# Layer 3 of a four-layer network: shared last chunks for pairs of experts, biases on GpSimd, gate and QR in full-array form

**Profiler page.** How to read it: one execution, slowest core, us unless ns; L and a number is a source line. 1 busy time by engine, 2 the same in 40 slices (tenths; PEclk the granted TensorE clock), 3 DMA queues, 4 the chain that set the end, 5 groups by cost and what they waited for, 6 DMA issues and landing times. The chain is left out here.

```text
span 1406.6 us, 36145 instructions
## 1 busy us (share of the span) xinstructions
PE 1305.7 (93%) x13352; PEld 1053.0 (75%) x13352; DVE 941.3 (67%) x2818; ACT 892.6 (63%) x1788; POOL 584.5 (42%) x670
## 2 busy tenths in 40 slices
PE   7988989989998998988999999899999999999998
PEld 4456767767777866677777777788888888888987
DVE  6679897888877646589777776865565655554331
ACT  3664776777766545576766767676665666665542
POOL 5666797898885321122424233332122221211110
PEclk9898999999998998999999999999999999999999
DMA  6331111111111101133222222121211111112100
GB/s 180 82 88 38 45 43 40 50 44 44 49 41 51 51 12 54 38 107 90 78 57 72 57 63 72 60 57 35 60 31 48 35 47 33 48 34 55 44 10 19
DMA packets 97925, 75.92 MB, mean 54 GB/s; under 512 B 25520, under 2 KB 83163, under 8 KB 97622
## 3 DMA queue, kind: packets, MB, share of 16 engines
q1 hardware_dynamic: 97750, 73.60, 18.6%
HBM read 43.04 MB, written 28.95 MB: 51 GB/s over the span
## 5 line engine op out<-in xcount | busy, mean ns | idle before, releaser
L1712 PE MATMUL p_B<-s_pC,s_H 128*128 128x144 f32 (+1 forms) x1920 | 252.6, 287 | 1.5 <-ACT s_H L1095 1.1
L1331 DVE TENSOR_REDUCE s_MX<-p_S 128x16 f32<-128x2048 f32 x96 | 219.1, 2283 | 46.8 <-PE p_S L1641 46.2
L1712 PEld LDWEIGHTS p_B<-s_pC,s_H 128*128 128x128 f32 (+1 forms) x1920 | 241.1, 190 | 5.3 <-ACT s_H L1095 1.6
L1048 ACT ACTIVATE s_Pm<-p_S 128x2048 f32<-128x2048 f32 x96 | 180.5, 1880 | 39.7 <-PE p_S L1655 39.2
L1095 ACT ACTIVATE s_H<-p_B,s_pC 128x512 f32<-128x512 f32 (+1 forms) x224 | 147.9, 687 | 83.8 <-PE p_B L1575 81.6
L912 POOL TENSOR_TENSOR s_s<-s_s,s_half 128x32 f32<-128x32 f32 x32 | 175.1, 5472 | 18.2 <-DVE s_s L1299 18.0
L908 POOL TENSOR_TENSOR s_OC<-s_OC,s_RB 72x256 f32<-72x256 f32 x96 | 72.2, 752 | 226.4 <-DMA s_RB<-sums 226.2
L1581 PE MATMUL p_B<-s_eye,s_QK 128*128 128x128 f32 x768 | 117.1, 284 | 3.2 <-DVE s_QT L1324 0.5
L916 POOL TENSOR_TENSOR s_X<-s_X,s_GA 128x144 f32<-128x144 f32 x96 | 47.9, 500 | 156.2 <-DVE s_GA L1350 154.0
L881 POOL TENSOR_SCALAR s_XHA<-s_X,s_MVA,s_VEA 128x48 f32<-128x48 f32 x96 | 55.4, 595 | 122.3 <-PE p_B L1615 121.7
L1581 PEld LDWEIGHTS p_B<-s_eye,s_QK 128*128 128x128 f32 x768 | 87.3, 143 | 19.0 <-issue 8.4
(11 more groups left out here) (317 smaller groups left out, 3074.0 us busy)
## 6 DMA issues: line engine op xcount, KB each, us to landing
heads<-s_OT SPq DMA_DIRECT2D x96, 256.0 KB, 2.3
s_GA<-gates SPq DMA_DIRECT2D x96, 72.0 KB, 3.0
s_GM<-gates SPq DMA_DIRECT2D x48, 144.0 KB, 3.2
s_OC<-heads SPq DMA_DIRECT2D x192, 36.0 KB
s_RB<-sums SPq DMA_DIRECT2D x192, 36.0 KB
s_QT<-s_MS SPq DMA_DIRECT2D x192, 8.0 KB
s_SG<-in_main SPq DMA_DIRECT2D x33, 72.0 KB, 2.4
out<-s_X SPq DMA_DIRECT2D x8, 288.0 KB, 3.2
```

The source lines that it names most:

```text
L1048: e.activation(Pm[n % 2][:, :], bank["s2", i][:, :], ACT.Exp, scale=SCALE).then_inc(SEM["ex"], 1)
L1331: e.tensor_reduce(MX[n % 2][:, :], bank["s1", i][:, :].rearrange("p (h k) -> p h k", h=NH), AX.X, ALU.max, negate=True).then_inc(SEM["mx"], 1)
L1712: ins = e.matmul(bk[:, 256 * i2:256 * i2 + C], H[k % 2][0:n, c, 128 * t:128 * t + 128], w2[l][0:n, 5 * x + c, :], start=(c == 0), stop=(c ...
```

**Timings so far.**

| | before |
|---|---|
| median of 3 runs | 1412.08 us (1411.99 to 1413.03) |
| the profiled execution | 1408.37 us, of which its span (first to last instruction) 1406.6 us |
| PE busy | 1305.7 us, 93% of the span |
| DVE, ACT, POOL busy | 941.3, 892.6, 584.5 us |
| granted TensorE clock | 0.971 |
| PE and POOL busy up to 486 us (layer 0, QR) | 435.3, 355.8 us |
| PE and POOL busy from 486 to 926 us (layers 1 and 2, start of 3) | 401.7, 138.6 us |
| PE and POOL busy from 926 us on (first gate to the end) | 468.8, 90.1 us |

**Reference program.**

```
U, _ = qr(P);  R = expm(A(cond));  z = x @ U
x = x + (z @ R - z) @ U.T                                  # layer 1
...
gate_logits = xf @ w_gate                                  # layer 3: 144 features to 4 experts
topk_logits, topk_idx = top_k(gate_logits, 2)
cw = sum(one_hot(topk_idx, 4) * softmax(topk_logits))      # one weight for each token and expert
hmid = gelu(einsum('tc,ech->eth', xf, w1) + b1)            # 576 hidden features for each expert
eo = einsum('eth,ehc->etc', hmid, w2) + b2
x = x + g_mlp * einsum('te,etc->tc', cw, eo)
```

**Modification.** Five things are changed.

1. **Shared last chunk.** In layer 3 the last 64 features of experts 0 and 1 are one chunk of 128, and those of 2 and 3 another. The even expert computes it ahead of its own four chunks, the odd one has only four. A group has 18 chunks instead of 20. Both experts' `dn` read all 128 rows of the shared chunk, against w2 with zeros in the other expert's half.
2. **Biases on POOL.** The 65th row with b2 is gone. A new step `bi` (m, hf) sums the four experts' biases, each times the token's weight, into MA on POOL: seven tensor_tensor of 128x288 one behind the other, each waiting for the one before. It waits for s_rw of its group and for the `de` of the group before. The first expert's `de` on DVE becomes an addition onto MA and waits for `bi`, and the routing's DVE instructions wait for an earlier group's `bi` and `de`.
3. **Gate.** `rt` is 16 split matmuls of four columns instead of eight plain ones; its weights are four more columns of WF. It now waits for the split tokens (`mxsl`), and the next group's split waits for it.
4. **Full array in the QR.** `qb` uses 128x128 of the array (zeros below), and the second matmul of `ru` 80 rows instead of 16.
5. **Costs and tables.** `Probe` has other costs (a change of the array's shape, SWITCH, is new), and all position tables have other numbers, so every engine's order is another one.

```diff
+def chunks(m, x):
+    return 4 if LAY[m // NG] == 3 and x % 2 else 5
...
-HOP = {"pe": 240, "act": 145, "dve": 130, "pool": 100, "sp": 60}
-LAND, LOAD, TURN = 2000, 1300, 60
+HOP = {"pe": 200, "act": 145, "dve": 115, "pool": 100, "sp": 60}
+LOAD, TURN, SWITCH, CLOCK = 1300, 20, 92, 1.02
...
         if e == "pe":
+            if p.tiling != tiling:
+                ns, tiling = ns + SWITCH, p.tiling
...
-EXPERT = {"up": (1.833, -1.922, 1.472), "ue": (0.273, -6.472, -0.107), "gm": (-2.945, 3.789, 4.115), "dn": (2.272, 4.306, 3.75),
-          "de": (3.727, -1.411, -1.839)}
+EXPERT = {"up": (1.195, -2.884, 1.336), "ue": (-4.57, -1.065, 9.708), "gm": (-11.006, 4.93, 5.584), "dn": (1.975, 5.113, 3.347),
+          "de": (3.951, 1.533, 6.263)}
...
+                elif stage == "bi":
+                    m, hf = i
+                    weight = lambda x: rw[:, m % 2, :].rearrange("p (b e) -> p b e", e=4)[:, 2 * hf:2 * hf + 2, x:x + 1].to_broadcast([128, 2, C])
+                    bias = lambda x: B2[:, x, :].unsqueeze(1).to_broadcast([128, 2, C])
+                    w.wait_ge(*at("rtv", m - 2 * NG, 1))
+                    w.wait_ge("d_pc3", 32)
+                    if m > 2 * NG:
+                        w.wait_ge(*at("de", HIDX[m - 1, 3], hf))
...
+                    step(e.tensor_tensor(MA[hf], bias(0), weight(0), ALU.mult))
+                    for x in range(1, 4):
+                        w.wait_ge("bq", count[0])
+                        step(e.tensor_tensor(TM[:], bias(x), weight(x), ALU.mult))
+                        w.wait_ge("bq", count[0])
+                        ins = e.tensor_tensor(MA[hf], MA[hf], TM[:], ALU.add)
...
                     w.wait_ge(*at("rt", m))
+                    if m >= 2:
+                        w.wait_ge(*at("bi", m - 2, 1))
+                        w.wait_ge(*at("de", HIDX[i[0] - 2, 3], 1))
...
+                        if x == 0:
+                            w.wait_ge(*at("bi", m - 2 * NG, hf))
                         w.wait_ge(*at("de", k - 1, hf))
...
-                            if x == 0:
-                                ins = e.tensor_scalar(MA[hf][:, i2, :], yv[:, i2, :], s, None, ALU.mult)
-                            else:
-                                ins = e.scalar_tensor_tensor(MA[hf][:, i2, :], yv[:, i2, :], s, MA[hf][:, i2, :], ALU.mult, ALU.add)
+                            ins = e.scalar_tensor_tensor(MA[hf][:, i2, :], yv[:, i2, :], s, MA[hf][:, i2, :], ALU.mult, ALU.add)
...
-                        e.matmul(bk[:, 4 * k:4 * k + 4], FM[0][:, c], wg1, start=True, stop=False)
-                        ins = e.matmul(bk[:, 4 * k:4 * k + 4], FM[1][0:16, c], wg2, start=False, stop=True)
+                        ins = mm_split(bk[:, 4 * k:4 * k + 4], XTM, WF[3], slice(128 * k, 128 * k + 128), slice(4 * FF, 4 * FF + 4), True)
...
-                            n = 128 if c < 4 else 65
-                            ins = e.matmul(bk[:, 256 * i2:256 * i2 + C], H[k % 2][0:n, c, 128 * t:128 * t + 128],
+                            n = 128 if c < 4 or l == 3 else 65
+                            hb = H[(x // 2 if l == 3 and c == 4 else k) % 2]
+                            ins = e.matmul(bk[:, 256 * i2:256 * i2 + C], hb[0:n, c, 128 * t:128 * t + 128],
...
-                    e.matmul(bk[:, :], U2[:, :], FM[1][0:16, :], start=False, stop=True).then_inc(SEM["ru"], 1)
+                    e.matmul(bk[:, :], U2[:, :], FM[1][:, :], start=False, stop=True).then_inc(SEM["ru"], 1)
...
-                    e.matmul(bk[0:64, 0:C - k], eye[0:64, k:k + 1].to_broadcast([64, 64]), T1[:, k:C], start=True, stop=True).then_inc(
+                    e.matmul(bk[:, 0:C - k], eye[:, k:k + 1].to_broadcast([128, 128]), TF[:, k:C], start=True, stop=True).then_inc(
```

More of the change, by code:

```diff
@@ L25 @@
 NE = {0: 1, 2: 1, 3: 4}
-FCOLS = {l: NE[l] * FF + 64 for l in LAY}
+FCOLS = {l: NE[l] * FF + (4 if l == 3 else 64) for l in LAY}
 NA = len(LAY) * B
@@ L106, in part @@
     def part(self, ns, table=None):
-        if self.name == "pe" and self.step not in self.parts:
-            ns += TURN
+        if self.name == "pe":
+            ns = CLOCK * (ns if self.step in self.parts else ns + TURN)
         p = Part(self.pending, ns, table)
@@ new lines @@
+STEP = {"mxt": (0.799, 1.034, 0.055), "up": (0.144, 0.892, 0.212), "dn": (1.724, 2.387, 0.381), "expert": (-2.54, 0.757, 0.882)}
+START = {"layer 2": 4.431, "layer 3": 5.104, "mlp": (2.6, 1.906, 3.842), "mlp last": (-1.183, 3.525, 3.937),
+         "mlp step": (4.101, 3.92, 1.331), "rot": 3.123, "rot step": 0.731, "qr": -0.152, "qr step": 0.5, "e1": -2.882,
+         "e1 step": 0.536, "e2": 3.665, "e3": -3.765, "e5": -1.232, "e6": 3.176, "sq": 7.21, "sq step": 1.439, "q1": 0.873,
+         "q2": -5.028, "switch": -3.373, "lend": -0.077, "mod 0": -0.323, "mod 2": 2.156, "mod 3": 2.729, "gates": -4.741,
+         "piece": 0.622, "wq 0": -6.908, "wf 0": -0.101, "wf step": 0.775, "wq 2": 12.292, "wf 2": 2.72, "wq 3": 1.23, "x": -5.52,
+         "x step": 0.366}
@@ L443, in order @@
             q = p + x * STEP["expert"][l]
-            for c in range(5):
+            for c in range(chunks(m, x)):
                 put(q + EXPERT["up"][l] + c * STEP["up"][l], "up", m, x, c)
@@ L452, in order @@
         if l == 2:
+            for hf in range(2):
+                put(p + GROUP["bi"][l] + 0.1 * hf, "bi", m, hf)
             put(p + (ne - 1) * STEP["expert"][l] + 3.0, "out", m)
```

197 lines of the change are left out of this document (120 added, 77 removed), and 14 rows, old and new, of the table TILE.

**Forecast.** PE was taken to bound the kernel from the first gate on, with idle time and fillers hiding part of earlier gains. Terms -14.6 - 5.4 - 1.4 - 2 - 4 - 5 + 4 = -28.4 us gave 1384 from 1412.1; range 1360 to 1406.

**Outcome.** New time over old: 0.9689, so faster.

The changed kernel takes 1367.2 us (median of 4 runs, 1362.75 to 1369.59) where the kernel before takes 1412.55 in the same series: a ratio of 0.9689, 95% interval 0.9648 to 0.9731, or 45 us less. A second series of both, on another occasion, gave 1375.1 and 1413.5, ratio 0.9743 (0.9693 to 0.9793), 38 us. The profiled executions stand 1408.37 against 1369.59 us.

The account below looks back on a forecast made before the run.

Parts of the forecast that it names:

- (a): Layer 3, behind the first gate: 16 shared chunks fewer at 0.91 us of PE each, -14.6 us, at worst 2 us less.
- (b): Layer 3's eight gates: each 1.73 us instead of 2.40, together -5.4 us; bounds -14 and +0.8.
- (c): Behind layer 3's gates: a shorter gate removes part of the half-clock stretches after four of eight, -2 us; bounds -6.8 and 0.
- (f): Layer 3: 112 more POOL bias instructions; second half late for the first expert's bank, possible normalization wait; +4 us, bounds 0 and +10.
- the prediction's slower rival: Layer 3: bias instructions take 1.2 us each, PE waits 6.9 us in each of 8 groups, 1435 us in all; chance 0.08.
- (d): QR, up to 486 us: full-array broadcasts and fewer shape changes free 7 to 12 us of PE; -4 us, bounds -12 and 0.
- (e): New costs and tables, mainly ahead of the first gate: more fillers against less waiting, -5 us; bounds -26 and +12.
- the 15 other shape changes: Behind the first gate: 15 fewer array shape changes besides the gate's own, 0.09 us each, -1.4 us.
- The rival of large early gains: Ahead of the first gate: idle time shrinks too, (d) and (e) give -10 and -20, 1363 us; chance 0.14.
- The rival that the fillers are real and in the way: First two stretches: 73 more fillers, (d) 0, (e) +10, bias waits 6; 1405 us, or 1399 with (e) +4; chance 0.12.

Follow-up runs that it names:

- The six executions with the same order: Changed kernel twice, plus its variants with shared chunks twice, plain gate, one bias instruction, bias steps doubled; last broadcast at 473.3 to 481.3 us, first gate at 915.8 to 929.7.
- the second execution: The changed kernel run again unmodified on another occasion: 1375.1 us, ratio 0.974 to the kernel before, 446.9 us from the first gate to the end.

**Why the prediction was right, and where it was not.**

**The direction, the place and the mechanism held.** The prediction said that from the first gate on every microsecond taken off PE comes off the end. It does: adding the chunks' work again costs 11 to 13.5 us, adding the gate's longer form 12 to 15, and the stretch moves with PE's busy time. The size did not: the prediction named 455 to 460 us for this stretch as its sign, and it is 444 to 447.

**Term (a), shared chunks, -14.6:** measured 11 to 13.5 by undoing. The place was right, the price a little too high.

**Term (b), gate, -5.4:** 1.79 us for a gate where 1.73 was worked out from the transposes of the earlier trace rows; 0.61 us less for each of eight, -4.9. The nearest row was the right one, and both bounds were far off.

**Term (c), clock, -2: at the low end.** The prediction had four falls and took a third of their price because nothing in one trace showed what a split gate does. One to three falls are left, so 2 to 5 us were gained against the profile of before; but in the new order a plain gate is followed by a fall seven times of eight, so that there the split form is worth 7 to 10 us, and with the old tables no split gate is followed by one. The rule to take a fraction of an unknown hid that all four falls began at the same kind of place.

**Term (f), biases, +4: wrong in its reading of the order.** The `dn` that the prediction took for the first expert's, and that the text on the order calls expert 0's, reads s_H1, the buffer of the odd experts, so it cannot be expert 0's: it belongs to the last expert of the group before. The gate was moved so far ahead that its own group's first `dn` comes 19 us behind it. The trace of the changed kernel, DVE in order of time, shows it:

```profile
1044.09 0.17 DVE L1503 TENSOR_TENSOR s_rw<-s_rt 128x16 f32<-128x16 f32 x1
...
1048.66 0.64 DVE L1519 SCALAR_TENSOR_TENSOR s_CQ<-p_B,s_rw,s_CQ 128x144 f32<-128x144 f32 x2 [4.14 <-PE p_B L1788]
1049.34 0.46 DVE L1527 TENSOR_TENSOR s_GM<-s_CQ,s_GM 128x288 f32<-128x288 f32 x1
...
1062.95 0.64 DVE L1519 SCALAR_TENSOR_TENSOR s_CQ<-p_B,s_rw,s_CQ 128x144 f32<-128x144 f32 x2 [1.83 <-PE p_B L1788]
```

The addition at 1048.66 is followed by L1527, the product with the gate that only the last expert has. The bias run starts when that is done (1049.94 on POOL), and the new group's first addition is at 1062.95, 7.3 us after its half's biases. The cost is 0. (The routing in the prediction's chain, 2.71 us, is 3.2 by the earlier trace rows; the chain that it belongs to is not the one that runs.) The second half of the term, a normalization queued behind the run of fourteen, was the true danger: it has 1.45 us to spare, and the prediction's slower rival would have come through it. It is nearer than the prediction had it: by the margin, waits begin at 0.1 us more for each instruction, and 10.5 us more in the run cost 11 us a group, the clock included.

On VectorE the biases cost 9 us of busy time (245.5 us against 236.3 with one instruction in seven), not the 36 that came from the rule of the Trainium skill, "SBUF — State Buffer", section "Who interferes with whom", with every instruction held up at the longest row's price. The trace agrees that there is contention, by those 9 us; it costs nothing that can be seen here, where VectorE has half its time free.

**Terms (d) and (e), -9 together for the stretches ahead of the gate: not settled as a number, wrong in kind.** The two profiles differ by 2.5 us there. The six executions with the same order differ by 14 among themselves and the kernel before has one profile, so the gain lies between 10 us and a loss of 4.

For (d) no run settles a gain from the broadcast's form. The prediction set its busy time, 0.42 us a step, against the pitch of other matmuls. By the same view as the earlier trace rows the new form's records are busy longer, 0.46 us a step:

```profile
0.00:479.00 479.00, 29.46 (x128) 21.26 (x128) 0.94 0.22 61
```

And the old steps with new tables, with the 64x64 form, reach the last broadcast at 475.9 us, the new steps with old tables at 493.4 (before: 485.6). So the 7 to 9 us that the stretch is shorter in the changed kernel's two profiles go rather with the order.

(e) was wrong in kind. I priced new tables as a small gain between two bounds. What the runs show is that steps and tables belong together: the steps of one kernel under the tables of the other are 1.1 and 1.4% slower than before, and 4 ns in one cost take 33 to 41 us from the changed kernel and 62 from the kernel before. I read this as tables that are fitted to one set of steps and one order, in both kernels, so that the stretches ahead of the gate came out alike; that reading is argued and not shown. Had I known this, the price of the case "the tables do not fit" would have been some 40 to 60 us, and it would have been the slower rival.

**What else the last stretch gave.** The forecast's sum for this stretch is -19.4, and 36.4 came (33.8 in the second execution). Against the kernel before, 11 to 13.5 of it are chunks, 4.9 the gate's length, 2 to 5 its clock and 1.4, by the prediction's estimate, the 15 other shape changes. These terms come to 19 to 25 us, near the sum, because errors of both signs met in it: (a) and (b) were too large by 2 to 4 us, (f) took 4 off the gain for nothing, and (c) gave up to 3 too little. Some 11 to 17 us are left, for which the prediction had no term: it priced the new order in (e) only ahead of the gate. Of these, 4.5 are idle time of PE (11.9 us in the earlier trace rows, 7.4 now), and about 2 are part of one tile's attention that now stands ahead of the first gate; the rest is not assigned. The new steps in the old order come to -19.0, next to the sum, but 5 to 6 us of that are moved work, so that agreement is luck. There is luck in the total too: between the two profiles the forecast is 17 us short behind the gate and 6.5 us too hopeful ahead of it.

The rival of large early gains did not happen, though the time came out near its 1363. The rival that the fillers are real and in the way is refuted: by the estimate above four fifths of the fillers' time would be idle without them, and they give back 62 us by the clock.

**What to carry to other kernels.**

Where a planner or hand-fitted tables set the order, a change of steps and its re-fitted order are one change: measure what an unfitted order costs by moving a constant a little, and don't price the tables as a term. When work is put on an engine with time to spare, look at what stands behind it in that engine's queue and at the margin of that, not only at the consumer of the new work. Before naming an instruction in an order by its neighbours, read its buffers: s_H1 would have told that the `dn` did not belong to the group's first expert.

**What the runs showed of the hardware.**

A gate of eight plain matmuls with four columns, 2.4 us long, was followed by 3.4 us at 1.2 GHz at seven of eight places, with the same work around it for which sixteen split matmuls, 1.8 us long, were followed by it at one to three; over all traces here it is four to seven of eight for plain gates and none to three for split ones, in different orders. Idle time costs more than itself: with bias steps doubled, PE was idle 58 us more and its work took another 30 at the lower clock. Fillers are worth their place only up to a point: of 91 us of planned ones (an estimate at 0.22 us each) 19 stood in the way of work and 62 were saved by the clock; of 91 us more 79 stood in the way and 31 were saved. On GpSimd a product of two broadcast operands of 128x288 (0.67 us) was faster than an addition of two plain ones (0.80 us).
